# Attention stage of a decoder layer: the loop around the middle fourteen groups written out, with constant wait values

## The chip, the cores and the metric

The kernel runs on one core of one Trainium2 chip. The metric is the device time of one execution in microseconds (us); the median of three runs before the change is 2312.06 us (2307.38 to 2315.43). A core has five engines with their own instruction streams: TensorE (PE in the profile; PEld is its weight load), VectorE (DVE), ScalarE (ACT), GpSimd (POOL) and SyncE (SP), which here only issues DMAs. Engines order themselves by semaphores: an instruction or a register operation waits until a semaphore has reached a value.

## The reference

A batch of 32 sequences, 128 tokens each, width 1024, goes through one pre-norm decoder layer: self-attention with 32 heads, a softmax attention over a context, and an int8 feed-forward. The change touches only the self-attention.

```python
def _L0_attn_ref(x, attn_qkvw, attn_qkvb, attn_ow, attn_ob):
    qkv = x @ attn_qkvw + attn_qkvb                 # 1024 -> 3072
    q, k, v = ...                                   # 32 heads of 32
    scores = jnp.einsum('bhqd,bhkd->bhqk', q, k) * scale
    probs = jax.nn.softmax(scores, axis=-1)
    ctx = jnp.einsum('bhqk,bhkd->bhqd', probs, v)
    return ctx @ attn_ow + attn_ob

x = x + _L0_attn_ref(_layernorm(x), qkvw, qkvb, ow, ob)
x = x + _L0_xattn_ref(ctx_4096, ctx_4096, _layernorm(x))
x = x + _L0_ffn_ref(_layernorm(x), weight, bias)
```

## The kernel before

The program has three phases. Phase 1 (`phase1`) is the attention up to the context vectors, and lasts from the start to about 1500 us; phases 2 and 3 (output projection and cross-attention, then the feed-forward) are not touched.

Phase 1 takes two batches (256 tokens) as a group, so there are 16 groups, `NG`. A group is 12 slots. Products with fp32 operands are made of three fp16 products (high and low parts), so weights and activations are stored in two parts. In slots 0, 3, 6, 9 TensorE makes a part of v (L759, 24 matmuls of 512 columns); in the other eight slots the q and k of four heads, a quad (L777, 48 matmuls of 256 columns). The rest of a quad's attention is spread over later slots: scores three slots later (L818), transposes of the probabilities (L801) and the product with v (L830) five slots later, so it often falls into the next group. `quad_at` says which quad of which group is due in a slot. L747 transposes the next group's normalised input, one tile in each of slots 4 to 11.

The other engines in a slot:

- ScalarE takes q and k out of PSUM (L449), computes exponentials (L460), writes the high part of the context (L478) and of the transposed input (L438), and in slot 3 normalises the next group's input (L433).
- VectorE splits q and k into parts (L599, L601), takes score maxima (L635) and scales them (L639), copies the transposed probabilities (L615), takes the reciprocal of the sums (L627), writes the low part of the context (L619) and of the transposed input (L592). In slot 2 it takes statistics of the next group's input (L574), and in slot 3 it works out the layer norm's coefficients, `ln_coefs`: L583, then L73 to L78, L585, L586, 15 small instructions each of which waits for the one before. L433 on ScalarE waits for the last of them.
- GpSimd multiplies the exponentials by the reciprocals (L401), two instructions for a quad.
- SyncE moves q and k of each quad through DRAM, `sp_bounce`: two DMAs out (L298), a wait for both to land, two DMAs back into `q_stack` or `k_stack` (L303, L305). That is 16 round trips a group, one after the other. It also loads the next group's input in slot 0 (`sp_x`, L250) and stores the context of the group before in slot 5 (`sp_ctx`, L313).

The order within an engine is the order in which the code calls the slots; nothing reorders it. Group 0 and group 15 are written out, since they have extra work (weights, and the preparation of later weights). Between them a hardware loop, `Fori`, runs seven times over a body of two groups (two, because buffers `xnT` and `v` alternate). In the body the group number is a register, so the values waited for are computed by register instructions. GpSimd's loop has one group a turn. `settle` is one more semaphore increment beside some of the register waits.

```python
        for s in range(SLOTS):
            slot(0, 0, s, True, False)
        with pe.Fori(0, NG // 2 - 1) as i:
            for s in range(SLOTS):
                slot(2 * i + 1, 1, s, False, False)
            for s in range(SLOTS):
                slot(2 * i + 2, 0, s, False, False)
```

Below, the start of a turn of the loop is called its seam. Between seven turns there are six jumps back; the loop is entered at 174.41 us and left at 1362.53 us by TensorE's clock of events.

Of the kernel before, what the change touches and what calls it, by code (L numbers as in the profile page):

```python
# [19 lines left out]
NG = NBATCH // GB  # L20
# [20 lines left out]
SLOTS = 4 + QUADS  # L41
# [3 lines left out]
def wait(eng, sem, value):  # L45

    if isinstance(value, int) and value <= 0:
        return
    eng.wait_ge(sem, value)


def settle(eng, shared):


    eng.sem_inc(shared["settled"], 1)
# [29 lines left out]
def phase1(nc, sb, pb, sem, dram, shared):  # L85
# [131 lines left out]
    def quad_at(g, s, lag, first, tail=False):  # L217


        at_slot = s - lag  # L220
        if at_slot < 0:
            if first:
                return None
            g, at_slot = g - 1, at_slot + SLOTS
        elif tail:
            return None
        return (g, 2 * (at_slot // 3) + at_slot % 3 - 1) if at_slot % 3 else None
# [13 lines left out]
    def sp_chunk(sp, n):  # L241
        c = order[n]
        if before_in_room(n) is not None:
            sp.wait_ge(w_lo, before_in_room(n) + 1)
            sp.wait_ge(w_hi, before_in_room(n) + 1)
        sp.dma_start(staged(n), w_d[:, c * CW:(c + 1) * CW].rearrange("(k p) n -> p k n", p=P)
                     ).then_inc(landed(n)[0], 16)

    def sp_x(sp, g):
        sp.dma_start(xg[:, :, :], x_d[bass.ds(g * GB, GB)].rearrange("b s h -> s b h")).then_inc(x_in, 16)  # L250

    def sp_slot(sp, g, par, s, first, last):
        if s == 0 and not last:
            wait(sp, xT_tr, 8 * (g + 1))
            settle(sp, shared)
            sp_x(sp, g + 1)
        if first and 6 <= s + 5 < NC_QKV:
            sp_chunk(sp, s + 5)
        if s == CTX_LAG - 1 and not first:
            sp_ctx(sp, g - 1)  # L260
        if last and s == 0:
            sp.wait_ge(xT_tr, 8 * NG)
            for n in range(2):
                sp.dma_start(fw[n], fw_d[n * P:(n + 1) * P, :]).then_inc(fw_in[n], 16)
        if last and 0 <= s - 2 < KT:
            n = s - 2
            sp.wait_ge(fq_ready, n + 1)
            sp.dma_start(fq_d[n], fq[n % 2]).then_inc(fq_out[n % 2], 16)
            if n + 2 < KT:
                sp.dma_start(fw[n % 2], fw_d[(n + 2) * P:(n + 3) * P, :]).then_inc(fw_in[n % 2], 16)  # L270
        if last and s == 10:
            sp.wait_ge(scb_ready, 1)
            with nc.allow_non_contiguous_dma(reason="1024 scales, once"):
                sp.dma_start(fs_d.rearrange("(k p) -> p k", p=P), scb[:, 2, :]).then_inc(fq_out[0], 16)
        if last and s in wo_load:
            n = wo_load[s]
            if n == 0:
                sp.wait_ge(w_lo, NC_QKV)
                sp.wait_ge(w_hi, NC_QKV)
            if n >= 2:  # L280
                sp.wait_ge(wo_absmax, n - 1)
            sp.dma_start(stage[:, n % 2, :, :], wo_d[:, n * CW:(n + 1) * CW].rearrange("(k p) n -> p k n", p=P)
                         ).then_inc(wo_cols_in[n % 2], 16)
        if quad_at(g, s, 1, first):
            sp_bounce(sp, quad_at(g, s, 1, first), 1)
        if quad_at(g, s, 0, first):
            sp_bounce(sp, quad_at(g, s, 0, first), 0)

    def sp_bounce(sp, quad, n):

        g, j = quad
        stack, room = (qst, kst)[n], bounce[j % 4, n]
        wait(sp, scores_ready, 16 * g + 2 * j - 6)
        settle(sp, shared)
        sp.wait_ge(qk_split, 32 * g + 4 * j + 2 * n + 2)
        settle(sp, shared)
        for part in (HI, LO):
            sp.dma_start(room[part].rearrange("d h t -> h d t"), qks[:, n, part, :]).then_inc(bounce_out[n], 16)  # L298
        sp.wait_ge(bounce_out[n], 32 * (8 * g + j + 1))
        settle(sp, shared)  # L300
        pair = HD * (1 - n)
        single = 2 * HD * n
        sp.dma_start(stack[pair:pair + 2 * HD, j % 4, :, :], room.rearrange("r d h t -> (r d) h t")  # L303
                     ).then_inc(stack_in[j % 4], 16)
        sp.dma_start(stack[single:single + HD, j % 4, :, :], room[HI]).then_inc(stack_in[j % 4], 16)  # L305

    def sp_ctx(sp, g):
        sp.wait_ge(ctx_lo, 8 * (g + 1))
        settle(sp, shared)
        sp.wait_ge(ctx_hi, 8 * (g + 1))  # L310
        settle(sp, shared)
        for b in range(GB):
            sp.dma_start(ctx_d[bass.ds(g * GB + b, 1)].rearrange("a p c k s -> p (a c) k s"),  # L313
                         cT[:, b, :, :, :]).then_inc(ctx_out, 16)

    def sync(sp):
        sp_x(sp, 0)
        for n in range(4):
            sp_chunk(sp, n)
        with nc.allow_non_contiguous_dma(reason="3072 biases, once"):  # L320
            sp.dma_start(bcol[:, :], b_d.rearrange("(j p) -> p j", p=P)).then_inc(bias_in, 16)
        sp.dma_start(vbias[:, :], b_d[2 * H:3 * H].rearrange("(a n) -> a n", a=1).to_broadcast([P, H])
                     ).then_inc(bias_in, 16)
        for n in (4, 5):
            sp_chunk(sp, n)

        def group(g, par, first=False, last=False):
            for s in range(SLOTS):
                sp_slot(sp, g, par, s, first, last)
        group(0, 0, first=True)  # L330
        with sp.Fori(0, NG // 2 - 1) as i:
            group(2 * i + 1, 1)
            group(2 * i + 2, 0)
        group(NG - 1, 1, last=True)
        sp_bounce(sp, (NG - 1, QUADS - 1), 1)
        sp.wait_ge(qk_ready, 16 * NG)
        shared["load_wo"](sp)
        sp_ctx(sp, NG - 1)
        sp.wait_ge(fq_out[0], 16 * (KT // 2 + 1))
        sp.wait_ge(fq_out[1], 16 * (KT // 2))  # L340
        shared["ctx_out"] = (ctx_out, 32 * NG)


    def gpsimd(po):

        g = nc.gpsimd
# [66 lines left out]
            chunk_scales(n)  # L413
        for s in range(SLOTS):
            slot(0, s, first=True)
        with po.Fori(1, NG) as g:
            for s in range(SLOTS):
                slot(g, s)
        for s in range(RECIP_LAG):
# [3 lines left out]
    def scalar(ac):  # L423
# [80 lines left out]
            chunk_hi(n)  # L504
        for s in range(SLOTS):
            slot(0, 0, s, True, False)
        with ac.Fori(0, NG // 2 - 1) as i:
            for s in range(SLOTS):
                slot(2 * i + 1, 1, s, False, False)
            for s in range(SLOTS):  # L510
                slot(2 * i + 2, 0, s, False, False)
        for s in range(SLOTS):
            slot(NG - 1, 1, s, False, True)
        for s in range(CTX_LAG):
# [3 lines left out]
    def vector(ve):  # L518
# [50 lines left out]

        def ln_batch(g, b):  # L570
            ve.wait_ge(x_in, 16 * (g + 1))
            settle(ve, shared)
            for i in range(2):
                v.bn_stats(stats[:, b, i, :], xg[:, b, 512 * i:512 * (i + 1)]).then_inc(ln_stats, 1)  # L574

# [2 lines left out]
        def ln_coefs(g):  # L578
            ve.wait_ge(ln_stats, 4 * (g + 1))
            st = Steps(ve, ln_steps, ln_ops * g)  # L580
            for b in range(GB):
                settle(ve, shared)
                st(v.bn_aggr(mv[:, b, :], stats[:, b, :, :].rearrange("p a c -> p (a c)")))  # L583
            rsqrt_newton(v, st, mv[:, :, 1], nwt[:, 0, :], nwt[:, 1, :], nwt[:, 2, :], st)
            st(v.tensor_scalar(nwt[:, 2, :], nwt[:, 1, :], XN_SCALE, None, ALU.mult))  # L585
            v.scalar_tensor_tensor(out=nwt[:, 3, :], in0=mv[:, :, 0], scalar=-1.0, in1=nwt[:, 2, :],  # L586
                                   op0=ALU.mult, op1=ALU.mult).then_inc(ln_coef, 1)
            assert st.n == ln_ops, st.n
# [114 lines left out]
        chunk_max(3)  # L703
        for s in range(SLOTS):
            slot(0, 0, s, True, False)
        with ve.Fori(0, NG // 2 - 1) as i:
            for s in range(SLOTS):
                slot(2 * i + 1, 1, s, False, False)
            for s in range(SLOTS):
                slot(2 * i + 2, 0, s, False, False)  # L710
        for s in range(SLOTS):
            slot(NG - 1, 1, s, False, True)
        for s in range(CTX_LAG):
# [3 lines left out]
    def tensor(pe):  # L717
# [125 lines left out]
        turn_bias()  # L843
        for s in range(SLOTS):
            slot(0, 0, s, True, False)
        with pe.Fori(0, NG // 2 - 1) as i:
            for s in range(SLOTS):
                slot(2 * i + 1, 1, s, False, False)
            for s in range(SLOTS):
                slot(2 * i + 2, 0, s, False, False)  # L850
        for s in range(SLOTS):
            slot(NG - 1, 1, s, False, True)
        for s in range(PV_LAG):
            slot(NG, 0, s, False, True, tail=True)

    return {"sync": sync, "gpsimd": gpsimd, "scalar": scalar, "vector": vector, "tensor": tensor}
def phase2(nc, sb, pb, sem, dram, shared):

# [717 lines left out]
```

## Time and profile before

| | before |
|---|---|
| median of three runs | 2312.06 us |
| the profiled execution's own time | 2314.16 us |
| its span, first to last instruction | 2312.0 us |
| TensorE busy in the span | 2016.5 us (87%) |
| VectorE, ScalarE, GpSimd busy | 1598.5, 1042.5, 522.0 us |
| mean granted clock of TensorE | 0.962 of full speed |

The page cuts the span in 40 slices. From slice 4 to slice 23 (some 170 to 1390 us, the middle groups) TensorE's digit is 9, over 90% busy, and VectorE's is 5 or 6. An engine's idle time is put down to what ended it ("releaser"); "issue" means that nothing in the profile was waited for. The rows of the views read closer stand further below.

### The profile page before, as it was taken

To read this page: it belongs to the slowest core of one execution; us is meant where nothing else is said; L and a number is where in the kernel's file an instruction comes from. 1 tells how busy PE (TensorE), PEld (TensorE's weight loads), DVE (VectorE), ACT (ScalarE), POOL (GpSimd) and SP (SyncE) were. 2 spreads that over 40 slices of the span, in tenths; PEclk is the share of its full clock that TensorE was granted. 3 is DMA by queue.
4 is the path that set the end of the run, shared out by engine and by line. 5 is a ranking of instruction groups with operands and counts; after the bars stand their busy time and mean duration, and the time that the engine had idled before them with its cause. 6 is when DMAs were issued, how large, how long until landed. Compare 5 with 4: busy or idle time off the path is not lost.

```text
span 2312.0 us, 47959 instructions
## 1 busy us (share of the span) xinstructions
PE 2016.5 (87%) x15590; PEld 1369.4 (59%) x15590; DVE 1598.5 (69%) x3832; ACT 1042.5 (45%) x2949; POOL 522.0 (23%) x471
## 2 busy tenths in 40 slices
PE   3579999999999999999999996479999999985776
PEld 2357777777777777777777774345455545443332
DVE  6566556656656656656656666558888888886998
ACT  3345464555555545545545554322222222225775
POOL 3121211211221121212112211111111111103776
PEclk8789999999999999999999998779999999998999
DMA  5313222222223232232322325442222222221222
GB/s 186 110 43 97 82 86 93 85 85 95 82 87 96 83 94 87 85 95 85 97 84 82 99 94 166 127 157 89 82 98 92 82 100 90 82 82 55 88 85 100
DMA packets 153843, 218.79 MB, mean 95 GB/s; under 512 B 17952, under 2 KB 99872, under 8 KB 153632
## 3 DMA queue, kind: packets, MB, share of 16 engines
q1 hardware_dynamic: 153632, 216.08, 28.1%
q8 instruction: 120, 1.97, 0.3%
q14 instruction: 91, 0.75, 0.1%
HBM read 146.81 MB, written 69.21 MB: 93 GB/s over the span
## 4 chain that ended last, share of the span: by engine, by line
issue 51%; DVE 22%; POOL 11%; PE 8%; ACT 4%; DMA 3%; SPq 1%; DVEq 1%; POOLq 0%; ACTq 0%
POOL probs L401 10%; PE oproj L1114 2%; DMA qk_bounce<-qk_parts 2%; DVE ln_newton L77 2%; DVE ln_newton L78 2%; DVE ln_newton L76 2%; DVE out_sb L1379 2%; PE acc L777 2%; ACT row L1016 2%; DVE x L1037 1%; PE trans L1123 1%; POOL x_bias L1290 1%; DVE w_max L524 1%; DVE ln_newton L1050 1%; DVE col_squares L1102 1%
## 5 line engine op out<-in xcount | busy, mean ns | idle before, releaser
L777 PE MATMUL acc<-xnT,qkv_w 128*128 128x256 f16 x6144 | 717.6, 276 | 0.0
L777 PEld LDWEIGHTS acc<-xnT,qkv_w 128*128 128x128 f16 x6144 | 607.2, 99 | 78.1 <-issue 3.6
L460 ACT ACTIVATE probs<-scores,neg_max,exp_scale 128x128 f32<-128x128 f32 x1024 | 455.6, 466 | 130.9 <-DVE neg_max L639 130.9
L401 POOL TENSOR_TENSOR probs<-probs,prob_recips 128x512 f32<-128x512 f32 x256 | 260.6, 1039 | 1095.2 <-DVE prob_recips L627 1087.8
L1114 PE MATMUL oproj<-wo,ctxT_in 128*128 128x512 f16 x1536 | 358.7, 381 | 18.4 <-DMA ctxT_in<-attn_ctx 10.5
L759 PE MATMUL acc<-qkv_w,xnT 128*128 128x512 f16 x1536 | 365.3, 389 | 8.4 <-DVE qkv_w L541 5.1
L449 ACT ACTIVATE qk<-acc,qk_bias_scaled,w_scales 128x256 f32<-128x256 f32 x256 | 148.3, 579 | 359.0 <-PE acc L777 318.0
L1114 PEld LDWEIGHTS oproj<-wo,ctxT_in 128*128 128x128 f16 x1536 | 148.9, 98 | 197.7 <-issue 31.7
L759 PEld LDWEIGHTS acc<-qkv_w,xnT 128*128 128x128 f16 x1536 | 150.4, 100 | 179.1 <-issue 33.4
L635 DVE TENSOR_REDUCE score_max<-scores 128x4 f32<-128x512 f32 x256 | 172.8, 675 | 77.7 <-PE scores L818 77.6
L460 ACT ACTIVATION_READ_ACCUMULATOR probs<-scores,neg_max,exp_scale 128x1 f32 x1024 | 218.6, 214 | 0.0
L980 POOL TENSOR_TENSOR x_in<-x_in,o_bias 128x1024 f32<-128x1024 f32 x32 | 76.3, 2386 | 470.6 <-DMA x_in<-in_x 470.6
L615 DVE COPY probsT<-probsT_ps 128x512 f32<-128x512 f32 x256 | 164.2, 681 | 23.7 <-PE probsT_ps L801 23.6
L619 DVE SCALAR_TENSOR_TENSOR ctxT<-pv_ps,ctx_scale,ctxT 128x256 f16<-128x256 f32 x128 | 61.4, 480 | 151.0 <-ACT ctxT L478 151.0
L801 PE MATMUL probsT_ps<-ident,probs 128*128 128x128 f32 x1024 | 140.3, 282 | 27.2 <-issue 14.7
L801 PEld LDWEIGHTS probsT_ps<-ident,probs 128*128 128x128 f32 x1024 | 121.7, 145 | 44.1 <-issue 16.3
L680 DVE SCALAR_TENSOR_TENSOR v<-acc,w_scales,v_bias 128x256 f32<-128x256 f32 x128 | 56.0, 479 | 117.6 <-PE acc L759 117.6
L1438 PE MATMUL ffn<-cbT,cxT 128*128 128x512 f16 x512 | 121.9, 383 | 6.7 <-ACT cxT L1313 6.7
L830 PE MATMUL pv_ps<-probsT,v 128*32 128x128 f32 x2048 | 87.7, 285 | 45.3 <-DVE probsT L615 23.1
L599 DVE CAST qk_parts<-qk 128x256 f16<-128x256 f32 x256 | 73.5, 287 | 72.1 <-DMA qk_bounce<-qk_parts 49.1
L601 DVE TENSOR_TENSOR qk_parts<-qk,qk_parts 128x256 f16<-128x256 f32 x256 | 109.0, 426 | 9.8 <-DVE qk_parts L599 1.2
L1016 ACT ACTIVATE row<-x,ln_newton 128x1024 f32 (+1 forms) x32 | 39.7, 1240 | 159.5 <-DVE ln_newton L1050 159.5
(152 smaller groups left out, 2402.0 us busy)
## 6 DMA issues: line engine op xcount, KB each, us to landing
qk_bounce<-qk_parts SPq DMA_DIRECT2D x512, 64.0 KB
x_group<-in_x SPq DMA_DIRECT2D x16, 1024.0 KB, 5.4
q_stack<-qk_bounce SPq DMA_DIRECT2D x128, 128.0 KB, 2.4
k_stack<-qk_bounce SPq DMA_DIRECT2D x128, 128.0 KB, 2.4
attn_ctx<-ctxT SPq DMA_DIRECT2D x32, 512.0 KB, 3.1
ctxT_in<-attn_ctx SPq DMA_DIRECT2D x32, 512.0 KB, 5.5
x_in<-in_x SPq DMA_DIRECT2D x32, 512.0 KB, 6.1
c<-in_ctx SPq DMA_DIRECT2D x32, 512.0 KB, 3.2
```

The source lines that it names most:

```text
L401: nc.gpsimd.tensor_tensor(probs[:, j % 2, b, :, :], probs[:, j % 2, b, :, :], rsum[:, j % 2, b, :].rearrange("p (h a) -> p h a", a=1).to_b ...
L449: nc.scalar.activation(qk32[:, n, :], bank[:, 0:GT], ACT.Identity, scale=wsc[:, 5, c:c + 1], bias=bscaled[:, jj:jj + 1]).then_inc(qk_evac, 1)
L460: ins = nc.scalar.activation(probs[:, j % 2, b, h, :], sc_ps[b][:, h, :], ACT.Exp, bias=negm[:, j % 2, b, h:h + 1], scale=escale[:, 0, j / ...
L601: v.tensor_tensor(qks[:, n, LO, :], qk32[:, n, :], qks[:, n, HI, :], ALU.subtract).then_inc(qk_split, 1)
L615: v.tensor_copy(pT[:, b, :, :], pT_ps[b][:, :, :]).then_inc(pT_evac, 1)
L635: v.tensor_reduce(mx[:, j % 2, b, :], sc_ps[b][:, :, :], AX.X, ALU.max).then_inc(max_done, 1)
L759: ins = t.matmul(acc_of(s, 0)[:, :], xT[par][:, xp, kt, b * S:(b + 1) * S], w[:, wp, kt, 2 * H + half * 512:2 * H + (half + 1) * 512], sta ...
L777: ins = t.matmul(acc_of(s, n)[:, 0:GT], w[:, wp, kt, col:col + P], xT[par][:, xp, kt, :], start=(kt == 0 and xp == wp), stop=(kt == KT - 1 ...
L801: ins = t.transpose(pT_ps[b][:, h, :], probs[:, j % 2, b, h, :], ident[:, :])
L830: ins = t.matmul(pv_ps[h * HD:(h + 1) * HD, b, :], vv[pq][:, b, head * HD:(head + 1) * HD], pT[:, b, h, :], start=True, stop=True, skip_gr ...
L1114: ins = t.matmul(a_ps[half][:, :], cin[par][:, xp, kt, :], wo[:, wp, kt, half * 512:half * 512 + 512], start=(kt == 0 and xp == wp), stop= ...
L1438: ins = t.matmul(m_ps[par][half][:, :], cxT[par][:, kt, :], cbT[:, kt, half * 512:half * 512 + 512], start=(kt == 0), stop=(kt == KT - 1))
```

## The change

Every engine's loop over the middle groups becomes a Python loop, so that 14 groups stand one after the other in its program, with no jump. The group number is then a Python integer, and every value waited for is a constant; the register operations go, and so do the `settle` increments. What each engine computes, its order, its buffers and its DMAs are the same. GpSimd's loop is written out too (15 groups).

```diff
     def sp_slot(sp, g, par, s, first, last):
         if s == 0 and not last:
             wait(sp, xT_tr, 8 * (g + 1))
-            settle(sp, shared)
             sp_x(sp, g + 1)
...
         wait(sp, scores_ready, 16 * g + 2 * j - 6)
-        settle(sp, shared)
         sp.wait_ge(qk_split, 32 * g + 4 * j + 2 * n + 2)
-        settle(sp, shared)
         for part in (HI, LO):
             sp.dma_start(room[part].rearrange("d h t -> h d t"), qks[:, n, part, :]).then_inc(bounce_out[n], 16)
         sp.wait_ge(bounce_out[n], 32 * (8 * g + j + 1))
-        settle(sp, shared)
...
         group(0, 0, first=True)
-        with sp.Fori(0, NG // 2 - 1) as i:
-            group(2 * i + 1, 1)
-            group(2 * i + 2, 0)
+        for g in range(1, NG - 1):
+            group(g, g % 2)
         group(NG - 1, 1, last=True)
...
-        with po.Fori(1, NG) as g:
+        for g in range(1, NG):
             for s in range(SLOTS):
                 slot(g, s)
...
         def ln_batch(g, b):
             ve.wait_ge(x_in, 16 * (g + 1))
-            settle(ve, shared)
...
             for b in range(GB):
-                settle(ve, shared)
                 st(v.bn_aggr(mv[:, b, :], stats[:, b, :, :].rearrange("p a c -> p (a c)")))
...
-        with pe.Fori(0, NG // 2 - 1) as i:
+        for g in range(1, NG - 1):
             for s in range(SLOTS):
-                slot(2 * i + 1, 1, s, False, False)
-            for s in range(SLOTS):
-                slot(2 * i + 2, 0, s, False, False)
+                slot(g, g % 2, s, False, False)
```

(VectorE's and ScalarE's loops are changed as TensorE's is; two `settle` lines go in `sp_ctx`. Fifteen lines fewer stand above, so L759 becomes L746, L801 becomes L788, and so on.)

TensorE at the seam, before: the last product of group 0, the entry of the loop, and the first transposes of the next group, whose waits take their value from registers.

```order
L777 MATMUL acc<-xnT,qkv_w 128x256 x23
L846 UNCONDITIONAL_BRANCH
L846 ISA
L49 REGISTER_ALU [waits norm_done]
L801 MATMUL probsT_ps<-ident,probs 128x128 [waits pT_evac]
L801 MATMUL probsT_ps<-ident,probs 128x128 x3
```

The same engine now, between two middle groups; the same holds between any two.

```order
L764 MATMUL acc<-xnT,qkv_w 128x256 [waits qk_evac]
L764 MATMUL acc<-xnT,qkv_w 128x256 x23
L788 MATMUL probsT_ps<-ident,probs 128x128 [waits pT_evac,norm_done]
L788 MATMUL probsT_ps<-ident,probs 128x128 x3
L788 MATMUL probsT_ps<-ident,probs 128x128 [waits pT_evac,norm_done]
```

The branch and the register instructions have gone, and the wait for GpSimd's product (`norm_done`) stands on the matmul itself.

VectorE in slot 3, before: the reciprocal and the start of `ln_coefs` in the loop.

```order
L627 RECIPROCAL prob_recips<-prob_sums 128x8 [waits exp_done]
L579 REGISTER_ALU
L583 BN_AGGR ln_mean_var<-ln_stats 128x2 [waits ln1_stats_done]
L67 ISA
L583 BN_AGGR ln_mean_var<-ln_stats 128x2 [waits ln1_steps]
L67 REGISTER_ALU
L73 TENSOR_SCALAR ln_newton<-ln_mean_var 128x2 [waits ln1_steps]
L67 REGISTER_ALU
L74 TENSOR_SCALAR ln_newton<-ln_newton 128x2 [waits ln1_steps]
```

And now:

```order
L616 RECIPROCAL prob_recips<-prob_sums 128x8 [waits exp_done]
L572 BN_AGGR ln_mean_var<-ln_stats 128x2 [waits ln1_stats_done]
L572 BN_AGGR ln_mean_var<-ln_stats 128x2 [waits ln1_steps]
L73 TENSOR_SCALAR ln_newton<-ln_mean_var 128x2 [waits ln1_steps]
L74 TENSOR_SCALAR ln_newton<-ln_newton 128x2 [waits ln1_steps]
```

A register operation stood ahead of every step and stands there no more; the steps and their waits are the same.

SyncE, one round trip of k in the loop, before:

```order
L49 ISA
L295 ISA [waits scores_ready]
L298 DMA qk_bounce<-qk_parts 4x32x256 [waits qk_split]
L298 DMA qk_bounce<-qk_parts 4x32x256
L299 ISA
L303 DMA k_stack<-qk_bounce 64x1024 [waits k_bounce_out]
L305 DMA k_stack<-qk_bounce 32x1024
```

And now:

```order
L295 DMA qk_bounce<-qk_parts 4x32x256 [waits qk_split,scores_ready]
L295 DMA qk_bounce<-qk_parts 4x32x256
L299 DMA k_stack<-qk_bounce 64x1024 [waits k_bounce_out]
L301 DMA k_stack<-qk_bounce 32x1024
```

The four DMAs are alone; what was between them were increments and register operations.

## Rows read from the trace of the kernel before

**Rows 1.** Busy time by engine of the loop's whole stretch; the second column is its length.

```profile
core 0: us, PE busy (x) PEld busy (x) DVE busy (x) ACT busy (x) POOL busy (x), PEclk, DMA share, GB/s
174.41:1362.53 1188.12, 1146.53 (x10530) 873.36 (x10529) 737.14 (x1835) 628.66 (x2270) 228.07 (x224) 0.99 0.28 88
```

**Rows 2.** TensorE's waits in it: us in total, times, longest.

```profile
PE pv_ps L830 <- DVE ctxT L619: 19.5, 13, 1.6
PE probsT_ps L801 <- issue: 14.7, 6, 2.9
PE acc L759 <- DVE xnT L592: 3.0, 8, 0.4
PE scores L818 <- DMA k_stack<-qk_bounce: 3.0, 3, 2.5
```

**Rows 3.** TensorE's timeline: start, length, group, idle before; slot 0 of three groups.

```profile
856.54 1.09 PE L801 MATMUL probsT_ps<-ident,probs 128*128 128x128 f32 x8 [2.88 <-issue]
...
865.02 1.04 PE L801 MATMUL probsT_ps<-ident,probs 128*128 128x128 f32 x8
...
941.07 1.04 PE L801 MATMUL probsT_ps<-ident,probs 128*128 128x128 f32 x8
...
948.35 1.04 PE L801 MATMUL probsT_ps<-ident,probs 128*128 128x128 f32 x8
...
1026.85 1.09 PE L801 MATMUL probsT_ps<-ident,probs 128*128 128x128 f32 x8 [2.48 <-issue]
...
1033.63 1.04 PE L801 MATMUL probsT_ps<-ident,probs 128*128 128x128 f32 x8
```

**Rows 4.** Windows view of the 7 us after two seams: PE busy, then granted clock.

```profile
856.54:863.54 7.00, 7.00 (x42) 3.35 (x43) 2.03 (x5) 1.04 (x2) 2.03 (x2) 0.76 0.24 69
1026.85:1033.85 7.00, 7.00 (x50) 3.81 (x51) 2.04 (x6) 1.04 (x2) 2.04 (x2) 1.00 0.26 77
```

**Rows 5.** Timeline, slot 3 of a loop group: GpSimd's product and VectorE's norm coefficients.

```profile
372.37 2.04 POOL L401 TENSOR_TENSOR probs<-probs,prob_recips 128x512 f32<-128x512 f32 x2 [5.11 <-DVE prob_recips L627]
...
372.76 0.67 DVE L73 TENSOR_SCALAR ln_newton<-ln_mean_var 128x2 f32<-128x2 f32 x1
373.47 0.96 DVE L74 TENSOR_SCALAR ln_newton<-ln_newton 128x2 int32<-128x2 int32 x1
374.47 0.16 DVE L76 TENSOR_TENSOR ln_newton<-ln_newton 128x2 f32<-128x2 f32 x1
374.95 0.16 DVE L77 SCALAR_TENSOR_TENSOR ln_newton<-ln_newton 128x2 f32<-128x2 f32 x1 [0.32 <-DVE ln_newton L76]
```

**Rows 6.** The same steps in group 0, which is written out.

```profile
72.55 0.17 DVE L73 TENSOR_SCALAR ln_newton<-ln_mean_var 128x2 f32<-128x2 f32 x1
72.75 0.17 DVE L74 TENSOR_SCALAR ln_newton<-ln_newton 128x2 int32<-128x2 int32 x1
72.96 0.16 DVE L76 TENSOR_TENSOR ln_newton<-ln_newton 128x2 f32<-128x2 f32 x1
```

**Rows 7.** Group 15, written out too: a GpSimd product and a VectorE step beside it.

```profile
1380.59 2.04 POOL L401 TENSOR_TENSOR probs<-probs,prob_recips 128x512 f32<-128x512 f32 x2 [12.01 <-DVE prob_recips L627]
...
1381.59 1.07 DVE L639 TENSOR_SCALAR neg_max<-score_max,exp_scale 128x4 f32<-128x4 f32 x1
```

**Rows 8.** SyncE's waits in the loop's stretch.

```profile
SPq L55 <- DMA qk_bounce<-qk_parts: 521.3, 224, 5.4
SPq L55 <- DVE qk_parts L601: 16.4, 14, 2.6
```

**Rows 9.** SyncE's timeline: two round trips' ends in the loop, one in group 15.

```profile
918.71 0.58 SPq L305 DMA_DIRECT2D q_stack<-qk_bounce  x1
919.55 1.08 SPq L298 DMA_DIRECT2D qk_bounce<-qk_parts  x2
...
923.38 0.57 SPq L305 DMA_DIRECT2D k_stack<-qk_bounce  x1
924.29 1.09 SPq L298 DMA_DIRECT2D qk_bounce<-qk_parts  x2
...
1450.14 0.58 SPq L305 DMA_DIRECT2D k_stack<-qk_bounce  x1
1450.90 1.08 SPq L298 DMA_DIRECT2D qk_bounce<-qk_parts  x2
```

**Rows 10.** TensorE's one long wait for a stack, in group 2.

```profile
277.97 1.04 PE L818 MATMUL scores<-k_stack,q_stack 96*128 96x128 f16 x8 [2.53 <-DMA k_stack<-qk_bounce]
```

**Rows 11.** The page: the instruction queue with the larger packets (packets, MB).

```profile
q8 instruction: 120, 1.97, 0.3%
```

More of the change, by code:

```diff
@@ L308, in sp_ctx @@
         sp.wait_ge(ctx_lo, 8 * (g + 1))
-        settle(sp, shared)
         sp.wait_ge(ctx_hi, 8 * (g + 1))
-        settle(sp, shared)
         for b in range(GB):
@@ L506, in scalar @@
             slot(0, 0, s, True, False)
-        with ac.Fori(0, NG // 2 - 1) as i:
+        for g in range(1, NG - 1):
             for s in range(SLOTS):
-                slot(2 * i + 1, 1, s, False, False)
-            for s in range(SLOTS):
-                slot(2 * i + 2, 0, s, False, False)
+                slot(g, g % 2, s, False, False)
         for s in range(SLOTS):
@@ L705, in vector @@
             slot(0, 0, s, True, False)
-        with ve.Fori(0, NG // 2 - 1) as i:
+        for g in range(1, NG - 1):
             for s in range(SLOTS):
-                slot(2 * i + 1, 1, s, False, False)
-            for s in range(SLOTS):
-                slot(2 * i + 2, 0, s, False, False)
+                slot(g, g % 2, s, False, False)
         for s in range(SLOTS):
@@ L845, in tensor @@
             slot(0, 0, s, True, False)
-        with pe.Fori(0, NG // 2 - 1) as i:
+        for g in range(1, NG - 1):
             for s in range(SLOTS):
-                slot(2 * i + 1, 1, s, False, False)
-            for s in range(SLOTS):
-                slot(2 * i + 2, 0, s, False, False)
+                slot(g, g % 2, s, False, False)
         for s in range(SLOTS):
```

## The prediction, made before the changed kernel was run

> **What bounds the kernel now.** I read the page's slices first: in the middle groups TensorE is over 90% busy and no other engine is near. Then the windows view of the loop's stretch, to have the bound in one number: 1188.12 us for 14 groups, 84.9 each, of which TensorE is busy 1146.53 [rows 1]. At most the difference, 41.6 us, plus what a low clock stretches, can be won. Third, TensorE's waits in that stretch [rows 2]; four lines hold 40.2 us of it, and they are the whole list of what the change could touch:
>
> - 19.5 us in 13 waits for VectorE's low part of the context, L619, once a group;
> - 14.7 us in 6 waits on "issue", all at L801;
> - 3.0 us in 8 waits for L592;
> - 3.0 us in 3 waits for `k_stack`, one of them 2.53 us [rows 10].
>
> **The seams.** The six waits on issue are the six jumps back: they stand at the first instruction of a turn, 170 us apart, and neither the entry of the loop nor its exit has one. The mean is 14.7 / 6 = 2.45 us, the longest 2.88 [rows 2, 3]. Nothing is waited for there but TensorE's own next instruction. Written out, there is no jump, and I take the wait as gone: **-14.7**. Bounds: 0, if the stall belongs to that point of the work and not to the jump, and the whole 14.7.
>
> The Trainium skill has two rules here that differ by a factor of twenty. "Runtime: NRT & Kernel Launch", section "Instruction fetch mechanics", says that a taken branch to a target outside the fetched blocks makes the engine wait for a fetch. "Advanced Engine Details and Errata", section "Control Flow Timing", gives a compare-and-branch about 108 ns; by that figure alone the six seams would be worth an estimated 0.6 us. The trace has 2.0 to 2.9 us a seam and so sides with the first.
>
> A seam costs a second time, through the clock. After the seam at 856.54 TensorE has a granted clock of 0.76 over 7 us (part of it at 1.2 GHz, the rest at 2.4), after the one at 1026.85 it has 1.00 [rows 4]. What that costs is the length of slot 0, from the first L801 to the next: 8.48 us at 856.54, 6.78 at 1026.85, and 7.28 in a group that starts in the middle of a turn, where slot 0 has a wait of 0.37 for L592 that the seam hides [rows 3]. Of the six seams five are like the first (8.27, 8.46, 8.47, 8.48, 8.47) and one like the second. The six slots sum to 48.9 us; as mid-turn slots they take 6 x 7.28 = 43.7: **-5.2**, the six new waits for L592 already in it. Bounds: 0 with the seams' own, and -8 if those waits vanish as well.
>
> **VectorE in slot 3.** TensorE's largest wait hangs on this chain: `ln_coefs` ends, ScalarE normalises (L433), then takes the context's high part, then L619. A shorter `ln_coefs` would shorten a wait of 1.5 us in every group. And it looks as if constant waits make it shorter: L73, L74 take 0.67 and 0.96 us in the loop [rows 5], 0.17 each in group 0, which has constants [rows 6]. The difference, 1.3 us, would be 14 x 1.3 = 18 us. I don't believe it, since the same two rows lie inside GpSimd's product: that runs from 372.37 to 374.41, L73 starts 0.39 after it, L74 ends 0.02 after it [rows 5]. Group 15 decides it: it has constants, and L639, 0.23 us where GpSimd rests, takes 1.07 there and ends at 1382.66 beside a product that ends at 1382.63 [rows 7]. What stretches these steps is GpSimd at work, and that stays. The one part that could be the registers' is the 0.32 us ahead of L77, seen in 7 of the 14 groups; half of it may reach TensorE, 7 x 0.15: **-1**. Bounds: 0, and -19.5 where the whole wait goes.
>
> The Trainium skill, "SBUF — State Buffer", says that VectorE, in some of its forms, and GpSimd take a shared port pair in turns and for a whole instruction. By this rule the chain keeps its length whatever the waits look like; it agrees with the two places above.
>
> **SyncE.** It is nearly as full as TensorE. In the 1188 us it waits 16.4 for VectorE [rows 8]; all else is its own round trips, (1188.1 - 16.4) / 14 = 83.7 us a group. With the change the pause between two round trips falls from 0.26 or 0.34 us (919.29 to 919.55, 923.95 to 924.29) to the 0.18 of group 15 (1450.72 to 1450.90) [rows 9]: 0.12 x 16 = 1.9 us, so 81.8 us a group. TensorE will need (1188.1 - 25) / 14 = 83.1. SyncE stays ahead by 1.3 us, and its gain is cover, not time. Except once: in group 2 the stack came 2.53 us late [rows 10], and the low clock after it cost as much as after a seam (8.48 - 6.78 = 1.7). By group 2 SyncE will have won 1.9 us a group, which leaves the wait near 0.6 or less and, since TensorE's waits of 1.5 us are followed by no low clock, full speed: **-4.2**. Bounds: 0 and -4.2; a new late stack elsewhere is the rival below.
>
> ScalarE and GpSimd: nothing. Their jumps are hidden behind TensorE's, and no wait of TensorE ends with them here. Groups 0 and 15 and phases 2 and 3 are unchanged; their start moves forward with the end of group 14, so what is won there is kept.
>
> **The sum.** -14.7 - 5.2 - 1 - 4.2 = -25.1 us. The profiled execution took 2314.2 us; it becomes 2289.1. It lay 2.1 above the median of the runs shown, so the median becomes 2312.1 - 25.1 = **2287 us**.
>
> **Rivals.**
>
> *SyncE takes over.* If its pauses stay as they are (the pause being the DMA issue's and not the register work's), it needs 83.7 us a group against TensorE's 83.1: TensorE waits 0.6 x 14 = 8.4 us for stacks, and the wait in group 2 stays, 4.2: 2287 + 12.6 = 2300. For it: its long issues (1.3 us where 0.58 is usual) come anyway. Against it: group 15's pause. 0.12.
>
> *VectorE's chain does shorten.* The registers, not GpSimd, stretch `ln_coefs`. Then the 18 us above come too: 2287 - 18 = 2269. For it: rows 5 against rows 6. Against it: rows 7. 0.08.
>
> *The seam stays.* The stall at L801 comes from something that falls on every second group; then only 5 us are won: 2307. Against it: entry and exit show none. 0.04.
>
> *Slower: straight-line code stalls at each fetch.* TensorE's code comes in packets: 1.97 MB in 120 [rows 11], for its 31,180 instructions on the page, so 63 bytes each. The loop ran 10,530 matmuls and as many weight loads: 1.33 MB, some 81 packets. If each new block of a program that is never repeated held TensorE for what a seam does, it would be 81 x 2.45 = 198 us, a time near 2485. The change loses as soon as a block costs over 25.1 / 81 = 0.31 us. Against it: the present body is two groups long, so some 74 of the 81 are already crossed without a jump, and TensorE shows no issue wait but at the seams [rows 2]. 0.04.
>
> By the Trainium skill, the section on fetching named above, crossing a block is mostly hidden; the trace agrees as far as it goes.
>
> **How the numbers follow.** The forecast, 2281 to 2293, has 0.69: its own width is the run-to-run spread of some 4 us either way and the small terms (group 2's 4.2 us, L592's 3). The rivals have 0.12, 0.08, 0.04 and 0.04, and 0.03 is left for what I don't see. The range goes from 2273, some way towards VectorE's gain, to 2300, SyncE's case; outside are most of the 0.08, and the cases of 0.04. This kernel's runs tell 0.3%, 7 us, from no change. Faster by more than that: the forecast, SyncE's case (12 us won, mostly), VectorE's: 0.89. Within it: the seam that stays and a part of SyncE's, 0.06. Slower: 0.05.
>
> **What would show it.** Right: no wait on issue at the transposes that open a group; granted clock 1.00 throughout the middle groups; about 83 us from group to group; the wait for L619 still there, about 1.4 us a group, with L73 and L74 still 0.7 and 1.0 us long; SyncE's pause 0.18 us; the wait for `k_stack` under 3 us in all. Wrong: a stage shorter by over 35 us (then VectorE's chain has shortened, or waits I took as fixed were the registers'), long waits for `k_stack` with low clock behind them, or issue waits strewn over the groups.

## The result, and the profile after

The changed kernel takes 2286.5 us (median of 6 runs, 2282.6 to 2290.2) against 2312.2 (6 runs). The ratio is 0.9896, with a 95% interval of 0.9869 to 0.9922: 25.7 us faster, where 25.1 was forecast (2287 us). The profiled execution's span is 2287.9 us against 2312.0.

Most steps can be read off directly. The windows view of the stretch of the fourteen groups after the change, from the first transposes of group 1 to those of group 15; columns as in [rows 1]:

```profile
173.52:1334.99 1161.47, 1136.90 (x10530) 869.62 (x10529) 734.09 (x1835) 628.72 (x2270) 228.44 (x224) 1.00 0.29 90
```

It took 1188.12 us [rows 1] and takes 1161.47, 26.65 less, at a granted clock of 1.00. TensorE's busy time has 9.6 of it (1146.53 to 1136.90 us, for the same matmuls), its waits most of the rest. TensorE's waits around it, from 150 to 1350 us (sum in us, times, longest), the answer to [rows 2]:

```profile
PE pv_ps L817 <- DVE ctxT L608: 17.7, 14, 1.3
PE acc L746 <- DVE xnT L581: 4.7, 15, 0.3
PE pv_ps L817 <- DVE probsT L604: 1.2, 1, 1.2
PE scores L805 <- DMA k_stack<-qk_bounce: 1.2, 4, 0.5
PE probsT_ps L788 <- POOL probs L394: 0.3, 1, 0.3
```

There is no wait on issue any more. The wait for the context's low part (L608 now) is still there, once a group. (The view is of 150 to 1350 us: the wait for L604 lies in group 0, one of those for L581 in group 15.)

In slot 3, the timeline shows the same picture as [rows 5], now with constant waits:

```profile
364.35 2.04 POOL L394 TENSOR_TENSOR probs<-probs,prob_recips 128x512 f32<-128x512 f32 x2 [5.10 <-DVE prob_recips L616]
...
364.62 0.79 DVE L73 TENSOR_SCALAR ln_newton<-ln_mean_var 128x2 f32<-128x2 f32 x1
365.44 0.96 DVE L74 TENSOR_SCALAR ln_newton<-ln_newton 128x2 int32<-128x2 int32 x1
366.44 0.16 DVE L76 TENSOR_TENSOR ln_newton<-ln_newton 128x2 f32<-128x2 f32 x1
366.64 0.16 DVE L77 SCALAR_TENSOR_TENSOR ln_newton<-ln_newton 128x2 f32<-128x2 f32 x1
```

L74 is as long as before and ends 0.01 us after GpSimd's product. L73 is longer by 0.12 us (0.79 for 0.67), and starts earlier in the product by the same 0.12: 0.27 us after the product's start, where it was 0.39. Only the pause ahead of L77 has gone.

SyncE's waits, the answer to [rows 8]:

```profile
SPq L299 <- DMA qk_bounce<-qk_parts: 549.1, 225, 6.1
SPq L293 <- DVE qk_parts L590: 41.0, 28, 2.4
```

It waited 16.4 us for VectorE and waits 41.0 now, in a shorter stretch. Its timeline, the ends of two round trips as in [rows 9]:

```profile
892.50 1.08 SPq L295 DMA_DIRECT2D qk_bounce<-qk_parts  x2
895.71 0.56 SPq L299 DMA_DIRECT2D q_stack<-qk_bounce  x1
896.31 0.58 SPq L301 DMA_DIRECT2D q_stack<-qk_bounce  x1
896.99 1.08 SPq L295 DMA_DIRECT2D qk_bounce<-qk_parts  x2
```

The pause from the last issue of one trip to the first of the next is 0.10 us (896.89 to 896.99), and a trip takes 4.49 us here (892.50 to 896.99) where one in the loop took 4.74 (919.55 to 924.29 in [rows 9]).

### The profile page after: what moved, and what is told of

Read it like the earlier page. It is cut to its first block, busy times and chain, and to the rows that moved or that the text cites. A ratio compares the mean times of both kernels' runs of the same rounds, so it can differ in the third digit from the quotient of the medians.

```text
span 2287.9 us, 44747 instructions
## 1 busy us (share of the span) xinstructions
PE 2011.6 (88%) x15590; PEld 1368.7 (60%) x15590; DVE 1593.9 (70%) x3832; ACT 1043.0 (46%) x2949; POOL 522.7 (23%) x471
## 4 chain that ended last, share of the span: by engine, by line
PE 40%; DVE 31%; issue 10%; ACT 8%; DMA 6%; SPq 2%; POOL 2%; DVEq 1%; ACTq 0%; POOLq 0%
PE acc L764 18%; PE acc L746 9%; DMA qk_bounce<-qk_parts 5%; PE probsT_ps L788 3%; DVE ln_newton L78 3%; ACT probs L453 3%; DVE ln_newton L77 2%; DVE ln_newton L76 2%; PE oproj L1099 2%; PE pv_ps L817 2%; DVE out_sb L1364 2%; DVE score_max L624 2%; ACT row L1001 2%; DVE x L1022 1%; PE trans L1108 1%
## 5 line engine op out<-in xcount | busy, mean ns | idle before, releaser
L746 PE MATMUL acc<-qkv_w,xnT 128*128 128x512 f16 x1536 | 359.5, 385 | 9.8 <-DVE qkv_w L532 5.1
L746 PEld LDWEIGHTS acc<-qkv_w,xnT 128*128 128x128 f16 x1536 | 148.2, 99 | 177.1 <-issue 20.2
L604 DVE COPY probsT<-probsT_ps 128x512 f32<-128x512 f32 x256 | 164.2, 681 | 7.8 <-PE probsT_ps L788 7.7
L608 DVE SCALAR_TENSOR_TENSOR ctxT<-pv_ps,ctx_scale,ctxT 128x256 f16<-128x256 f32 x128 | 61.5, 480 | 152.2 <-ACT ctxT L471 152.2
L788 PE MATMUL probsT_ps<-ident,probs 128*128 128x128 f32 x1024 | 138.9, 279 | 15.5 <-POOL probs L394 15.3
L788 PEld LDWEIGHTS probsT_ps<-ident,probs 128*128 128x128 f32 x1024 | 120.7, 144 | 32.0 <-POOL probs L394 20.1
L669 DVE SCALAR_TENSOR_TENSOR v<-acc,w_scales,v_bias 128x256 f32<-128x256 f32 x128 | 56.0, 479 | 106.6 <-PE acc L746 106.6
```

The lines of the kernel that those rows point to most:

```text
L604: v.tensor_copy(pT[:, b, :, :], pT_ps[b][:, :, :]).then_inc(pT_evac, 1)
L746: ins = t.matmul(acc_of(s, 0)[:, :], xT[par][:, xp, kt, b * S:(b + 1) * S], w[:, wp, kt, 2 * H + half * 512:2 * H + (half + 1) * 512], sta ...
L788: ins = t.transpose(pT_ps[b][:, h, :], probs[:, j % 2, b, h, :], ident[:, :])
```

## The experiments

Times are medians; ratios are to the kernel before, run on the same chip. "Stretch" is the profiled length from group 1 to group 15, beside 1188.1 us before and 1161.5 after; the last two columns are for it.

The kernel before was run again beside the experiments, with medians of 2315.7 us (17 runs) beside e1 to e4 and 2314.4 (16 runs) beside e5 to e8, so that two medians of this table can differ by some 3 us for that alone. Where a kernel is compared with the changed one, the text gives the stretch and the difference of the ratios too; such a difference is good to some 8 us either way.

| | time, us | ratio (95%) | stretch, us | k_stack waits, us | SyncE waits for VectorE, us |
|---|---|---|---|---|---|
| before | 2312.2 | | 1188.1 | 3.0 | 16.4 |
| after | 2286.5 | 0.9896 (0.9869 to 0.9922) | 1161.5 | 1.2 | 41.0 |
| e1: two turns of six groups | 2314.1 | 0.9998 (0.9985 to 1.001) | 1183.1 | 13.1 | 4.0 |
| e2: TensorE alone loops | 2305.9 | 0.9958 (0.9943 to 0.9973) | 1177.4 | none | 57.5 |
| e3: SyncE alone loops | 2303.0 | 0.9948 (0.9935 to 0.9960) | 1175.4 | 14.3 | 3.2 |
| e4: no product in slot 3 | 2269.4 | 0.9789 (0.9772 to 0.9807) | 1144.2 | 1.1 | 25.0 |
| e5: e1, SyncE written out | 2291.7 | 0.9898 (0.9872 to 0.9923) | 1166.4 | 0.8 | 34.8 |
| e6: before, SyncE written out | 2313.2 | 0.9990 (0.9977 to 1.0004) | 1186.0 | none | 61.8 |
| e7: ScalarE's order | 2275.5 | 0.9826 (0.9804 to 0.9849) | 1151.9 | 2.9 | 27.7 |
| e8: ScalarE's and VectorE's | 2272.6 | 0.9818 (0.9796 to 0.9839) | 1144.1 | 0.7 | 31.5 |

### Jumps or registers: two turns of six groups

```diff
-        with pe.Fori(0, NG // 2 - 1) as i:
-            for s in range(SLOTS):
-                slot(2 * i + 1, 1, s, False, False)
-            for s in range(SLOTS):
-                slot(2 * i + 2, 0, s, False, False)
+        with pe.Fori(0, 2) as i:
+            for k in range(1, 7):
+                for s in range(SLOTS):
+                    slot(6 * i + k, k % 2, s, False, False)
+        for g in (13, 14):
+            for s in range(SLOTS):
+                slot(g, g % 2, s, False, False)
```

The same on every engine, from the kernel before (GpSimd's last, written-out groups are 13 to 15).

> Groups 1 to 12 stand in a loop of two turns of six groups on every engine, with register waits and settle increments as before; groups 13 and 14 are written out. One jump back is left of six. Theory (the jumps cost): five of six seams are won, TensorE shows one wait on issue of 2 to 3 us, and the time is that of the changed kernel plus one seam, 2286.5 + (14.7 + 5.2)/6 = about 2290. Rival (the register waits cost): twelve of fourteen groups still have them, so most of the 26 us is missing and the time is above 2305.

Nothing was won: 2314.1 us, ratio 0.9998. Against the forecast of my own theory that is a plain miss, and by the numbers the rival is right. But five of the six seams did go. TensorE's waits in this kernel:

```profile
PE pv_ps L840 <- DVE ctxT L627: 20.4, 14, 1.7
PE scores L828 <- DMA k_stack<-qk_bounce: 13.1, 14, 1.7
PE acc L769 <- DVE xnT L600: 5.1, 14, 0.4
PE probsT_ps L811 <- issue: 1.9, 1, 1.9
```

One wait on issue is left, of 1.9 us; in the place of the others stand 14 waits for `k_stack`, once a group. SyncE's side of it:

```profile
SPq L55 <- DMA qk_bounce<-qk_parts: 531.8, 225, 6.0
SPq L55 <- DVE qk_parts L609: 4.0, 10, 0.7
```

SyncE has no slack left, 4.0 us in 1183: it paces the stage. (1183.1 - 4.0) / 14 = 84.2 us a group, and TensorE waits for it. Twice the clock falls as well. Once is behind the seam. The other has no seam near it: in the group of 461 us, a wait of 0.98 us for the stack and one of 1.75 us for L627 are followed by a granted clock of 0.66 over 5 us. The same two waits in the group of 970 us, the first of them longer, leave the clock at 1.00. The four rows of TensorE's timeline, and the windows view of TensorE alone (length, busy time, clock):

```profile
445.22 0.62 PE L828 MATMUL scores<-k_stack,q_stack 96*128 96x128 f16 x8 [0.98 <-DMA k_stack<-qk_bounce]
...
461.29 0.65 PE L840 MATMUL pv_ps<-probsT,v 128*32 128x128 f32 x16 [1.75 <-DVE ctxT L627]
...
954.51 0.62 PE L828 MATMUL scores<-k_stack,q_stack 96*128 96x128 f16 x8 [1.44 <-DMA k_stack<-qk_bounce]
...
970.64 0.64 PE L840 MATMUL pv_ps<-probsT,v 128*32 128x128 f32 x16 [1.75 <-DVE ctxT L627]
```

```profile
461.00:466.00 5.00, 4.71 (x39) 0.66 0.23 68
970.00:975.00 5.00, 4.36 (x51) 1.00 0.24 70
```

What decides between the two groups isn't shown.

The stretch got 5.0 us shorter, and what follows it took 4.4 us more in the profiled execution; the time did not move. Why the 5.0 us are not seen in the time isn't shown.

### One engine at a time: TensorE, then SyncE, in the loop

From the changed kernel, one engine gets its loop back (for SyncE with its `settle` increments).

```diff
-        for g in range(1, NG - 1):
-            for s in range(SLOTS):
-                slot(g, g % 2, s, False, False)
+        with pe.Fori(0, NG // 2 - 1) as i:
+            for s in range(SLOTS):
+                slot(2 * i + 1, 1, s, False, False)
+            for s in range(SLOTS):
+                slot(2 * i + 2, 0, s, False, False)
```

> The changed kernel, but TensorE alone keeps the loop of seven turns and its register waits; the other four engines are written out. Theory: the seams are TensorE's own stalls, so six waits on issue of 2 to 3 us and the low clock behind most of them come back, 2286.5 + 14.7 + 5.2 = about 2306. Rival (a seam needs several engines to jump at once, or the gain is the others' constants): under 2293.

2305.9 us, as the theory had it; by the ratios it is 14 us above the changed kernel, by the stretch 15.9. TensorE's waits:

```profile
PE pv_ps L817 <- DVE ctxT L608: 18.1, 14, 1.3
PE probsT_ps L788 <- issue: 14.6, 6, 2.8
PE acc L746 <- DVE xnT L581: 3.3, 9, 0.4
```

The six seams are back with 14.6 us, though no other engine jumps: the stall is TensorE's own. The low clock came behind two of them only (five before), so that the stretch is 15.9 us longer than after the change and not 20.

```diff
-        for g in range(1, NG - 1):
-            group(g, g % 2)
+        with sp.Fori(0, NG // 2 - 1) as i:
+            group(2 * i + 1, 1)
+            group(2 * i + 2, 0)
```

> The changed kernel, but SyncE alone keeps its loop, register waits and settle increments. This is the rival named in the prediction: by its price, 83.7 us a group for SyncE against TensorE's 82.9, the waits for k_stack grow to 0.8 x 14 = 11 us and the time is near 2298. Against it: if half of the 83.7 was time that SyncE lost to the seams of all engines and not to its registers, the time stays within 4 us of 2286.5.

2303.0 us, by the ratios 12 us above the changed kernel (0.9948 - 0.9896, of 2312), by the stretch 13.9. Waits of TensorE:

```profile
PE pv_ps L824 <- DVE ctxT L615: 18.4, 14, 1.5
PE scores L812 <- DMA k_stack<-qk_bounce: 14.3, 12, 1.7
PE acc L753 <- DVE xnT L588: 4.7, 15, 0.3
```

What the prediction's rival said would follow is real, and so is its price: with its register waits SyncE takes (1175.4 - 3.2) / 14 = 83.7 us a group, to the tenth the number that the prediction had, and TensorE waits 14.3 us for stacks. The rival's premise is not: it took the pause to be the DMA issue's own, and the pause went when the register waits and the `settle` increments went.

The other side of this run matters as much. SyncE is here as slow as before, and the kernel is still faster than the one before: ratio 0.9948 (0.9935 to 0.9960), some 12 us, 12.8 in the stretch.

### Does SyncE explain the first experiment, and did it matter before?

Two kernels with only SyncE written out, its `settle` increments in the attention phase gone too: one from the kernel of two turns, one from the kernel before. The edit of the first:

```diff
-        with sp.Fori(0, 2) as i:
-            for k in range(1, 7):
-                group(6 * i + k, k % 2)
-        for g in (13, 14):
-            group(g, g % 2)
+        for g in range(1, NG - 1):
+            group(g, g % 2)
```

> As the kernel of two turns of six groups (register waits on TensorE, VectorE, ScalarE and GpSimd, one jump back), but SyncE alone is written out with constant waits. Theory formed from the runs so far (without seams, SyncE's own pace with register waits, 83.8 us a group, is the bound): the waits for k_stack fall from 13.1 us to under 3, VectorE's and ScalarE's registers cost little, and the time is 2286.5 + 3.3 for one seam + a few us = 2290 to 2296. Rival (the registers of the other engines cost the rest): above 2304.

2291.7 us, in the stated 2290 to 2296. Four engines still have their register waits here, for twelve groups, and one seam is left (1.7 us on issue); against the changed kernel the stretch is 4.9 us longer.

> The kernel before, but SyncE alone is written out with constant waits; all seams stay. Theory: the seams leave SyncE time enough, so its faster pace wins only the late stack of group 2 and the low clock behind it, 4 us: 2308 beside 2312. Rival (SyncE's pace was a cost of the kernel before as well): about 16 us won, as much as it costs with the others written out, 2296.

2313.2 us, ratio 0.9990 with an interval that holds 1. The waits for `k_stack` are gone, and SyncE waits 61.8 us for VectorE, so it was much faster; but nobody needed it. TensorE's waits there:

```profile
PE pv_ps L823 <- DVE ctxT L612: 20.1, 14, 1.6
PE probsT_ps L794 <- issue: 15.9, 6, 2.9
PE acc L752 <- DVE xnT L585: 3.1, 8, 0.4
```

Expected were 4 us; the stretch got 2.1 us shorter, and the time can't tell that from nothing.

Read together, first by the time and then by the stretch: SyncE's written-out waits alone win nothing that can be measured (e6; 2.1 us). Five of the six jumps alone win nothing either (e1; 5.0 us). Both together win nearly all (e5; 21.7 us). With no jump and no register wait anywhere but on SyncE 12 us are won (e3; 12.8), and with SyncE's gone too some 25 (after; 26.7).

### VectorE's long steps: without GpSimd's product

In slot 3 GpSimd's product is left out and only its semaphore raised: one quad in eight keeps probabilities that are not normalised, so this kernel's work is not complete.

```diff
+                if s == 3:
+                    po.sem_inc(norm_done, GB)
-                for b in range(GB):
+                for b in range(GB if s != 3 else 0):
                     nc.gpsimd.tensor_tensor(
```

> The changed kernel without GpSimd's two multiplications in slot 3 of every group (the probabilities of one quad in eight stay unnormalised); its semaphore is raised without them. Theory (GpSimd's product stretches VectorE's steps L73 and L74): these take 0.17 us each, the wait of TensorE for L608 falls from 1.30 us to under 0.2, and 14 x 1.2 = 17 us are won, 2269. Rival (the steps are long for a reason of their own, such as waiting for the statistics written just before): L73 and L74 stay at 0.8 and 0.96 us and the time stays at 2286.

2269.4 us, as the theory said; the stretch is 17.3 us shorter, of 17 expected (by the ratios, with four runs, it is 25). The steps in all 16 groups (tile view of the norm's coefficients; shortest, median, longest in ns):

```profile
L73 DVE TENSOR_SCALAR ln_newton<-ln_mean_var x16: 168/169/170, 9.0 to 1261.8; 128x2 f32<-128x2 f32 x16
```

The median was 672 in the kernel before and 790 after the change; no step is over 170 without the product. TensorE's wait for the context's low part falls from 17.7 us to 0.3. The constant waits had not touched this chain.

### A faster version: what ScalarE does while it waits

The last two start from what this showed: TensorE's largest wait hangs on `ln_coefs`, then ScalarE's normalisation of 2.4 us, then the context's high part, though the high part needs none of it. It only stands behind. ScalarE idles 6 us ahead of the normalisation. The chain in one group of the changed kernel:

```profile
368.61 2.37 ACT L426 ACTIVATE x_group<-x_group,ln_newton 128x1024 f32<-128x1024 f32 x2 [6.22 <-DVE ln_newton L575]
370.88 0.45 ACT L471 ACTIVATE ctxT<-pv_ps,ctx_scale 128x256 f16<-128x256 f32 x1
371.37 0.48 DVE L608 SCALAR_TENSOR_TENSOR ctxT<-pv_ps,ctx_scale,ctxT 128x256 f16<-128x256 f32 x1 [0.82 <-ACT ctxT L471]
371.91 0.65 PE L817 MATMUL pv_ps<-probsT,v 128*32 128x128 f32 x16 [1.30 <-DVE ctxT L608]
```

```diff
-            if s == 3 and not last:
+            if s == 4 and not last:
                 normalise(g + 1)
```

In slot 4 the normalisation stands behind the context's part. That is the whole edit.

> The changed kernel with ScalarE's normalisation (L426) moved from slot 3 to slot 4, behind the context's high part (L471), which then runs in the 6 us in which ScalarE waits for VectorE's coefficients. Theory (TensorE's wait for L608 hangs on that order): L608 comes right behind VectorE's copies, the wait falls from 1.30 to about 0.4 us and 14 x 0.9 = 12 us are won, 2274. Rival (VectorE is no sooner free, or SyncE's pace takes over): 2282 to 2287.

2275.5 us: 11 less by the medians, 16 by the ratios, 9.6 in the stretch, where 12 were expected. The timeline of slots 3 and 4:

```profile
362.08 0.47 ACT L471 ACTIVATE ctxT<-pv_ps,ctx_scale 128x256 f16<-128x256 f32 x1 [1.65 <-PE pv_ps L817]
...
366.64 2.38 ACT L426 ACTIVATE x_group<-x_group,ln_newton 128x1024 f32<-128x1024 f32 x2 [4.09 <-DVE ln_newton L575]
...
368.50 0.47 DVE L608 SCALAR_TENSOR_TENSOR ctxT<-pv_ps,ctx_scale,ctxT 128x256 f16<-128x256 f32 x1
...
369.03 0.65 PE L817 MATMUL pv_ps<-probsT,v 128*32 128x128 f32 x16 [0.39 <-DVE ctxT L608]
```

L471 runs at 362.08, 4.6 us ahead of the normalisation, and L608 no longer waits for it; TensorE's wait is 0.39 us, and what is left of it is VectorE's own queue.

```diff
+            if s == 4 and not (first or last or tail):
+                v_out(g, par, 3, False)
...
-            if s % 3 == 0 and not tail:
+            if s % 3 == 0 and not tail and (s != 3 or first or last):
+                v_out(g, par, s, first)
...
```

(VectorE's output of v in slot 3, L669, moves behind the context's low part in slot 4; `v_out` is its old code, made a function. e7's edit is in this kernel too.)

> As the one before, and on VectorE the output of v of slot 3 (L669, 0.87 us) moved behind the low part of the context (L608) in slot 4. Theory: the wait for L608 goes to 0 and 14 x 1.3 = 18 us are won against the changed kernel, 2268. Rival: the next wait takes its place, for x_group's normalisation at L734 or for k_stack with SyncE at 80.0 us a group against TensorE's 81.6, and the time is that of the one before or above it, 2274 or more.

2272.6 us, ratio to the kernel before 0.9818 (0.9796 to 0.9839): the fastest of these kernels whose work is complete. TensorE's waits:

```profile
PE acc L752 <- DVE xnT L581: 4.7, 15, 0.3
PE pv_ps L823 <- DVE probsT L604: 1.2, 2, 1.0
PE probsT_ps L794 <- POOL probs L394: 0.8, 3, 0.3
PE scores L811 <- DMA k_stack<-qk_bounce: 0.7, 2, 0.5
```

The wait for L608 has gone and none took its place in the middle groups. The stretch is 17.4 us shorter than after the change, the forecast 18. The profiled span is 19.7 us shorter, the ratios say 18 and the medians 14. The medians differ by only 3 from the version before, with overlapping intervals, so the last step's share in the time is not settled.

## Why the prediction was right

**The stall at the seams, -14.7.** Right. It is gone after the change, and comes back with 14.6 us when TensorE alone gets its loop back. Two seams in the kernels of six-group turns were shorter, 1.9 us (e1) and 1.7 (e5). The branch to code that must be fetched is by the Trainium skill ("Runtime: NRT & Kernel Launch", "Instruction fetch mechanics") what stalls; the runs show that the stall belongs to TensorE's jump, and nothing in them shows the fetch itself.

**The low clock, -5.2.** Right. The granted clock is 1.00 for all fourteen groups after the change. How often a seam is followed by the low clock varies: five of six before, two of six in e2, and what decides it isn't shown.

**VectorE's chain, -1.** Right in kind: 19.5 us in 13 waits became 17.7 in 14, 1.27 us each. The gain lies where the reason given puts it: in the seven groups with a pause ahead of L77 the waits fell by 2.2 us in all (1.57 to 1.59 us each became 1.07 to 1.30), in the seven others they grew by 0.3. The rival with 18 us more, which rows 5 and 6 alone would have made the likeliest, is refuted twice: by the steps' lengths after the change and by the run without the product. The rule of the Trainium skill named there (a port pair that VectorE and GpSimd take in turns) agrees: 0.79 and 0.96 us beside the product, 0.17 without it.

**The late stack of group 2, -4.2.** Right in the stretch: the waits for `k_stack` fell from 3.0 us to 1.2, none over 0.5. With the 1.7 us of low clock behind the long one that makes 3.5 of the 4.2.

**SyncE's pace.** The step that was mis-sized, without harm to the sum. The pause was taken from group 15 (0.18 us, the most frequent value there) and fell to 0.10. Group 15 has constant waits, but before the change it still has the `settle` increments, which the change takes out as well; after it group 15's pause is 0.10 too (1424.04 to 1424.14 us). Of the loop's 0.26 to 0.34 us the increments are thus some 0.08, the register operations 0.08 to 0.16. The wait for a landing became shorter too, by 0.05 us in the median. 81.8 us a group were forecast; it is (1161.5 - 41.0) / 14 = 80.0. Its slack on TensorE, which needs 83.0, is 2.9 us a group, not 1.3. By the same comparison of paces SyncE would have stayed ahead with 81.8 too; no run has that pace.

What the prediction did not see is how its terms hang together. It wrote 20 us down to the seams and called SyncE's gain "cover, not time". The experiments show that the 20 us are had in full only with that cover. Remove the seams and keep SyncE's register waits, and TensorE waits 13.1 us (e1) or 14.3 (e3) for stacks, where it waited 3.0: SyncE had used TensorE's stalls to catch up. The rival "SyncE takes over" had this in it at 12.6 us; e3 measures 12 by the ratios, 13.9 in the stretch. SyncE's part alone is worth nothing that can be measured (e6). The seams' part is worth nothing in e1 and 12 us in e3. The two differ by 7.7 us of stretch, and in at least three things: one seam with the low clock behind it, a second fall of the clock, and the register waits of the four other engines. No run takes these apart.

**The sum.** The stretch gave 26.65 us, where the forecast has 25.1; group 1 starts 0.9 us earlier; and the rest of the program took 3.4 us more in the profiled execution (2287.9 - 1335.0 against 2312.0 - 1362.5). Of that 1.9 lie in phase 2, whose code is the same. From the first to the last projection it takes 547.5 us before, 549.4 after, and 548.1 to 552.4 in e1 to e4, so I take this for scatter. In the profiles of all ten kernels the part behind the stretch takes 948.7 to 953.9 us. That the median moved by 25.7 us, so close to 25.1, is luck to that extent: the agreement in the stretch is 1.5 us.

**The slower rival**, a stall at each new block of code, is refuted: TensorE's longest straight program shows no issue wait in the whole of phase 1 (the one of 1.2 us in phase 2 is there before as well).

## What to carry to other kernels

A stall on the busiest engine is also the time in which the second-busiest catches up. Before pricing its removal, work out the pace of the next engine with its own waits taken out (here 83.7 us a group for a queue that only issues DMAs, against the 83.0 that TensorE needs without its stalls), and speed up both in one change. Tried one by one, here the first looked worthless in one kernel (e1) and worth half in another (e3), and the second looked worthless (e6).

When a step is long in one place and short in another, look at what the other engines do at that moment before blaming the code around it. And where the fullest engine waits at the end of a chain, look for a link that only stands behind another in its queue: one line moved on an engine that is 45% busy won 9.6 us of the stretch and 11 to 16 of the time.

## What the runs showed of the hardware that I had not expected

Register waits, with the `settle` increments beside them, cost SyncE more than the pause between issues: a round trip fell from 4.74 to 4.49 us or less, of which 0.16 to 0.24 is the pause. No run takes the increments out and leaves the register waits. TensorE, VectorE, ScalarE and GpSimd together took the same register work with little loss (e5 is 4.9 us behind in the stretch, one seam of 1.7 us included).

The low clock needs no seam, and a long wait is not enough for it. It came once behind waits of 0.98 and 1.75 us in one group (e1, 461 us), and not behind waits of 1.44 and 1.75 us in another (e1, 970 us). It came behind five seams of 2.0 to 2.9 us and not behind one of 2.48 (before), behind two of 2.4 and 2.5 and not behind four of 2.2 to 2.8 (e2). In the stretch after the change, where no wait of TensorE is over 1.3 us, it never came. What decides it these runs don't show.
